# Routed experts: lists of constant pair numbers, and longer rings of fetched and stored rows

### Which function is being tuned?

```
x2     = rmsnorm(hid, ln2_w)                          # 1024 tokens x 256
probs  = softmax(x2 @ gate_w.T)                       # 16 experts
top_w, top_i = top_k(probs, 4);  top_w /= sum(top_w)
act    = silu(x2 @ w1[e].g) * (x2 @ w1[e].u)          # 176 wide, expert e
routed = sum over the 4 chosen e of top_w * (act @ w2[e])
shared = (silu(x2 @ sg) * (x2 @ su)) @ sh_down        # 352 wide
out    = hid + routed + shared
```

### Which lines change?

**Lists.** `dve_probs` no longer normalises: the four best are found on the exponentials, and the three softmax instructions go to `dve_weights`, behind the lists. The pair's number no longer depends on the place: its high part is a constant per tile of tokens (`hi16`, one small copy on GpSimd), its low part a constant per partition and rank, and both are offset by 128 tokens so that 0 means an unused row. So four instructions of `dve_places` go, `dve_rows` makes one product and not two, and ACT makes the other (`act_low`). `dve_tokens` takes the token as the number shifted right by two, and gives the unused rows their own place in two further instructions; memory gets 128 padding rows ahead (`PAD`), filled by a third store of SP.

On DVE the four `dve_rows` follow each other directly behind `dve_places`, then `dve_shared` 1 and 2, `dve_tokens`, the last residual, `dve_weights`, `dve_shared` 3, the shared sum and `dve_slot_experts`; the residual of g = 2 goes ahead of the mixture. On TensorE the prefix stands in the middle of the second gate/up, and the four `pe_list` directly behind the third.

**Rings.** Fetched rows lie in a ring of 20 (four tiles of `xg`, eight of `h`, eight of `hT`), with eight semaphores: gather s waits on GpSimd for gather s - 8 to land. Eighteen gathers come ahead of the first scatter; the other 29 are spread over the first 38 scatters. Stored rows lie in a ring of 8, in `acc`, with four semaphores: scatter s waits on GpSimd for scatter s - 4 to land, and ACT for scatter s - 8.

The diff, cut to its core:

```diff
-EARLY_HIGH = {0: (1, 2), 1: (3, 4), 2: (5, 6), 3: (7, 8, 9, 10)}
+EARLY_HIGH = {0: (1, 2), 1: (3,), 2: (4, 5, 6), 3: (7, 8, 9, 10)}
-RING = 8
+RING = 20
+FIRST = 18
+SPREAD = 38
+OUTS = 8
+LANES = 8
+PAD = 128
...
-        ysb = hx[:, 0, 0, :].rearrange("p (b d) -> p b d", b=4)
+        ysb = acc
...
-        RG = [xg[:, i, :] for i in range(4)] + [h[:, i, :] for i in range(RING - 4)]
+        RG = [xg[:, i, :] for i in range(4)] + [h[:, i, :] for i in range(NT)] \
+            + [hT[:, i // 4, i % 4 * D:(i % 4 + 1) * D] for i in range(NT)]
...
+            sp.dma_start(x2d[0:PAD, :], h[:, 0, :]).then_inc(s_xd, 16)
...
         def pool_gather(pool, s):
+            if s >= LANES:
+                pool.wait_ge(s_ga[s % LANES], 16 * (s // LANES))
             if s >= RING:
                 pool.wait_ge(n4.tr, TURNED + s - RING + 1)
...
         def pool_scatter(pool, s):
+            if s == 0:
+                pool.wait_ge(s_rt, RT_DST)
+            elif s >= OUTS // 2:
+                pool.wait_ge(s_sc[s % (OUTS // 2)], 16 * (s // (OUTS // 2)))
             pool.wait_ge(s_oe3, 2 * H3 + s + 1)
...
+            pool.tensor_copy(hi16[:, 0:NT], cst[:, C_VAL:C_VAL + NT]).then_inc(s_ix, 1)
...
-            for s in range(RING + 2):
+            for s in range(FIRST):
                 pool_gather(pool, s)
-            for s in range(SLOTS + 3):
-                if s + RING + 2 < SLOTS:
-                    pool_gather(pool, s + RING + 2)
-                if s >= 3:
-                    pool_scatter(pool, s - 3)
+            due = FIRST
+            for s in range(SLOTS):
+                pool_scatter(pool, s)
+                while due < min(SLOTS, FIRST + -(-(s + 1) * (SLOTS - FIRST) // SPREAD)):
+                    pool_gather(pool, due)
+                    due += 1
...
         def act_slot_out(act, s):
             act.wait_ge(s_dn, SHARES + s + 1)
-            if s >= 4:
-                act.wait_ge(s_sc[s % 4], 16 * (s // 4))
+            if s >= OUTS:
+                act.wait_ge(s_sc[s % (OUTS // 2)], 16 * (s // (OUTS // 2) - 1))
+            elif s == 0:
+                act.wait_ge(s_rt, RT_TOK)
+                act.wait_ge(s_yx, ADDED)
...
+        def act_low(act, k):
+            act.wait_ge(s_rt, RT_POS + 3 * k + 1)
+            act.wait_ge(s_yx, 3)
+            act.activation(Vk[k][:, 1, :, :], Hk[k], ACT.Copy, scale=cst[:, C_VAL + NT + k:C_VAL + NT + k + 1])\
+               .then_inc(s_vl, 1)
...
                 act_silu(act, v)
+                if v in (1, 2):
+                    for k in range(2 * v - 2, 2 * v):
+                        act_low(act, k)
...
         def pe_list(pe, k):
-            pe.wait_ge(s_rt, RT_POS + 4 * k + 4)
+            pe.wait_ge(s_rt, RT_POS + 3 * k + 3)
+            pe.wait_ge(s_vl, k + 2)
...
             pe_gate_up(pe, 0)
-            pe_gate_up(pe, 1)
+            pe_gate_up(pe, 1, (0,))
             pe_prefix(pe)
+            pe_gate_up(pe, 1, (1,))
             pe_down(pe, 0)
             pe_gate_up(pe, 2)
+            for k in range(TOPK):
+                pe_list(pe, k)
             pe_down(pe, 1)
-            pe_list(pe, 0)
             pe_gate_up(pe, 3)
-            pe_list(pe, 1)
             pe_down(pe, 2)
-            pe_list(pe, 2)
-            pe_list(pe, 3)
+            pe_gate_up(pe, 4)
             pe_down(pe, 3)
-            pe_gate_up(pe, 4)
             pe_gate_up(pe, 5)
...
         def dve_probs(dve):
             dve.wait_ge(s_rx, 1)
-            dve.tensor_reduce(sums[:, :], pr[:, :, :], AX.X, ALU.add).then_inc(s_rt, 1)
-            dve.wait_ge(s_rt, 5)
-            dve.reciprocal(sums[:, :], sums[:, :]).then_inc(s_rt, 1)
-            dve.wait_ge(s_rt, 6)
-            dve.tensor_tensor(pr[:, :, :], pr[:, :, :], wide(sums[:, :]), ALU.mult).then_inc(s_rt, 1)
-            dve.wait_ge(s_rt, 7)
...
-            for i, v in enumerate((vhi16, vlo16)):
-                dve.tensor_tensor(Vk[k][:, i, :, :], Hk[k % 2], v[:, k, :].unsqueeze(1).to_broadcast(shape), ALU.mult)\
-                   .then_inc(s_rt, 1)
+            dve.tensor_tensor(Vk[k][:, 0, :, :], Hk[k], hi16[:, 0:NT].unsqueeze(1).to_broadcast(shape), ALU.mult).then_inc(s_rt, 1)
...
         def dve_tokens(dve):
             dve.wait_ge(s_pf, 2 + TOPK)
-            half = prod[:, 448:448 + SLOTS]
-            dve.tensor_tensor(half, LS_PS[:, 0:SLOTS], cst[:, C_DST:C_DST + SLOTS], ALU.add).then_inc(s_rt, 1)
-            dve.wait_ge(s_rt, RT_TOK - 3)
-            dve.tensor_tensor(dst[:, :], LS_PS[:, SLOTS:2 * SLOTS], half, ALU.add).then_inc(s_rt, 1)
+            dve.tensor_copy(trash[:, :], LS_PS[:, 0:SLOTS]).then_inc(s_rt, 1)
             dve.wait_ge(s_rt, RT_TOK - 2)
-            dve.tensor_single_scalar(tok[:, :], dst[:, :], 2, ALU.logical_shift_right).then_inc(s_rt, 1)
+            dve.tensor_tensor(code[:, :], LS_PS[:, SLOTS:2 * SLOTS], trash[:, :], ALU.add).then_inc(s_rt, 1)
             dve.wait_ge(s_rt, RT_TOK - 1)
-            dve.tensor_scalar(tok[:, :], tok[:, :], float(N - 1), None, ALU.min).then_inc(s_rt, 1)
+            dve.tensor_single_scalar(tok[:, :], code[:, :], 2, ALU.logical_shift_right).then_inc(s_rt, 1)
+            dve.scalar_tensor_tensor(trash[:, :], code[:, :], 0.0, cst[:, C_DST:C_DST + SLOTS], ALU.is_equal, ALU.mult).then_inc(s_rt, 1)
+            dve.wait_ge(s_rt, RT_DST - 1)
+            dve.tensor_tensor(dst[:, :], code[:, :], trash[:, :], ALU.add).then_inc(s_rt, 1)
...
             dve_places(dve)
+            for k in range(TOPK):
+                dve_rows(dve, k)
             dve_shared(dve, 1)
-            dve_rows(dve, 0)
-            dve_residual(dve, 2)
-            dve_rows(dve, 1)
-            dve_rows(dve, 2)
             dve_shared(dve, 2)
-            dve_rows(dve, 3)
+            dve_tokens(dve)
+            dve_residual(dve, 3)
+            dve_weights(dve)
             dve_shared(dve, 3)
-            dve_residual(dve, 3)
             dve_shared_out(dve, 0)
             dve_slot_experts(dve)
-            dve_tokens(dve)
-            dve_weights(dve)
```

More of the change, by code:

```diff
@@ L59 @@
 C_LOWB, C_ROW, C_SLOT, C_NUM, C_LOW, C_THR, C_VAL, C_DST, CONSTS = 0, 128, 256, 304, 352, 608, 616, 648, 696
[L60 to L63, removed]
+RT_MASK = 6 + 2 * NT
+RT_POS = RT_MASK + 10 + NT
+RT_TOK = RT_POS + 3 * TOPK + 3
+RT_DST = RT_TOK + 2
+RT_W = RT_DST + 10
+RT_ESL = RT_W + 4
 def decoder_kernel(nc, x_in, tok_in, ctxT_in, wqT_in, wkT_in, wvT_in, woT_in, vec_in, bo_in, ffn_qk_in, ffn_v_in, ffn_o_in,
@@ L1363, in decoder_kernel @@
         row = sb("row", [P, NT, TOPK], I32)
-        val = sb("val", [P, NT, TOPK], I32)
-        vhi = sb("vhi", [P, NT, TOPK], I32)
-        row16, pb16, vhi16, vlo16 = (sb(n, [P, TOPK, NT], BF16) for n in ("row16", "pb16", "vhi16", "vlo16"))
+        row16, pb16 = (sb(n, [P, TOPK, NT], BF16) for n in ("row16", "pb16"))
+        hi16 = sb("hi16", [P, 2 * NT], BF16)
+        code = sb("code", [P, SLOTS], I32)
+        trash = sb("trash", [P, SLOTS])
         wkk = sb("wkk", [P, NT, TOPK])
@@ L1389, in decoder_kernel @@
               for k in range(TOPK)]
-        Hk = [prod[:, i * NT * SLOTS // 2:(i + 1) * NT * SLOTS // 2].bitcast(BF16).rearrange("p (s t) -> p s t", t=NT)
-              for i in range(2)]
+        Hk = [diag[:, i, :, :].rearrange("p k n -> p (k n)")[:, 0:NT * SLOTS // 2].bitcast(BF16).rearrange("p (s t) -> p s t", t=NT)
+              for i in range(TOPK)]
         index16 = xg[:, :, :].rearrange("p a d -> p (a d)").bitcast(BF16)
@@ L1420, in decoder_kernel @@
         s_yx = sem("s_yx")
-        DONE, TURNED, SHARES, ADDED, STORED = 16, 4, 2 * SC, 8, 32
-        s_ga = [sem(f"s_ga{i}") for i in range(RING)]
-        s_sc = [sem(f"s_sc{i}") for i in range(4)]
+        DONE, TURNED, SHARES, ADDED, STORED = 16, 4, 2 * SC, 8, 48
+        s_ga = [sem(f"s_ga{i}") for i in range(LANES)]
+        s_sc = [sem(f"s_sc{i}") for i in range(OUTS // 2)]
+        s_vl = s_bqs
         s_ta = sem("s_ta")
@@ L1460, in sp_moe @@
             sp_expert(sp, 3, GROUPS[3])
-            for b in range(4):
-                sp.wait_ge(s_sc[b], 16 * ((SLOTS - 1 - b) // 4 + 1))
-            view = yb[0:TOPK * N, :].rearrange("(g t p k) d -> g p t (k d)", g=4, p=P, k=TOPK)
+            for b in range(OUTS // 2):
+                sp.wait_ge(s_sc[b], 16 * ((SLOTS - 1 - b) // (OUTS // 2) + 1))
+            view = yb[TOPK * PAD:TOPK * (PAD + N), :].rearrange("(g t p k) d -> g p t (k d)", g=4, p=P, k=TOPK)
             for g in range(4):
@@ L1548, in act_slot_out @@
             act.wait_ge(s_dn, SHARES + s + 1)
[L1549 to L1551 removed]
+            if s >= OUTS:
[3 more added lines that the diff above has]
+                act.wait_ge(s_yx, ADDED)
+            act.activation(ysb[:, s % OUTS, :], YS_PS[s % 2][:, 0:D], ACT.Copy).then_inc(s_oe3, 1)
         def act_diag(act, g, k):
[L1555 removed]
+            act.wait_ge(s_rt, RT_W)
             act.activation(diag[:, g, k, :], ident[:, :], ACT.Copy, scale=wkk[:, 2 * g + 1, k:k + 1]).then_inc(s_gh, 1)
+        def act_low(act, k):
```

(21 more changed lines are left out.)

52 lines of the change are left out of this document (22 added, 30 removed).

### What did one profiled run look like?

One profiled execution on the slowest core, in us unless ns is written; L12 is line 12 of the kernel. 1 busy time (PEld: TensorE's weight loads), 2 busy tenths in 40 slices (PEclk: granted clock), 3 DMA queues, 4 the chain that ended last, 5 costly groups with the idle time before them and its releaser, 6 DMA issues.

```text
span 639.7 us, 13377 instructions
## 1 busy us (share of the span) xinstructions
PE 600.3 (94%) x4039; PEld 523.1 (82%) x4049; DVE 444.9 (70%) x1159; ACT 350.9 (55%) x1120; POOL 315.5 (49%) x399
## 2 busy tenths in 40 slices
PE   7788888999898999999999999997999999998997
PEld 4677676799778999999999999996888887787874
DVE  4695788878857777777777777776698874444324
ACT  2567887643466756666657666664642444443320
POOL 7888886201634333333333333325203787777740
PEclk9899999999999999999999999999999999999899
DMA  5998830040000201010010202050661622233328
GB/s 174 222 164 214 155 47 2 1 154 2 0 1 1 68 2 66 0 49 16 5 61 0 66 0 66 0 174 3 154 183 29 209 84 99 100 107 99 109 68 318
DMA packets 27985, 52.36 MB, mean 82 GB/s; under 512 B 4235, under 2 KB 16011, under 8 KB 27851
## 3 DMA queue, kind: packets, MB, share of 16 engines
q1 hardware_dynamic: 22371, 38.79, 22.7%
q0 software_dynamic: 4512, 12.33, 5.9%
q10 hardware_dynamic: 1056, 0.66, 0.6%
HBM read 39.31 MB, written 12.45 MB: 81 GB/s over the span
## 4 chain that ended last, share of the span: by engine, by line
PE 67%; POOL 11%; DVE 7%; DMA 5%; issue 5%; ACT 3%; another core or an unknown queue 1%; SPq 1%; ACTq 0%; POOLq 0%; DVEq 0%
PE bank L228 46%; POOL yb L1491 3%; PE bank L1134 3%; PE bank L1683 3%; DMA yb<-hx,dst 2%; PE bank L1219 2%; PE bank L1126 2%; POOL xg L1486 2%; DMA hx<-yb 2%; PE bank L499 2%; POOL p L620 2%; PE bank L1611 2%; POOL h L1486 1%; PE bank L515 1%; DMA x<-in 1%
## 5 line engine op out<-in xcount | busy, mean ns | idle before, releaser
L273 POOL TENSOR_TENSOR p_sb<-p_sb,prec 128x256 f32<-128x256 f32 (+1 forms) x128 | 62.1, 506 | 165.7 <-DVE prec L267 165.7
L610 ACT ACTIVATE p<-bank,nmax 128x256 f32<-128x256 f32 (+1 forms) x128 | 52.5, 425 | 20.3 <-DVE nmax L602 19.7
L620 POOL TENSOR_TENSOR p<-p,rec 128x512 f32<-128x512 f32 x48 | 50.1, 1052 | 16.7 <-DVE rec L615 16.4
L1491 POOL DMA_INDIRECT yb<-hx,dst x47 | 48.3, 1028 | 18.9 <-issue 11.0
L228 PE MATMUL bank<-hTh,w3h 128*128 128x512 f32 x128 | 52.8, 413 | 1.9 <-DVE hTl L222 1.9
L228 PE MATMUL bank<-hTh,w3l 128*128 128x512 f32 x128 | 50.5, 394 | 0.0
L228 PE MATMUL bank<-G,xTh 128*128 x188 | 50.3, 350 | 0.0
L228 PE MATMUL bank<-hTl,w3h 128*128 128x512 f32 x128 | 50.0, 391 | 0.0
L1551 ACT ACTIVATE hx<-bank 128x256 f32<-128x256 f32 x47 | 18.0, 384 | 58.2 <-DMA yb<-hx,dst 47.0
L1683 PE MATMUL bank<-wd,hx 88*128 x188 | 50.0, 389 | 0.0
L260 ACT ACTIVATE p_sb<-bank,nmax 128x256 f32<-128x256 f32 x64 | 30.4, 475 | 28.1 <-DVE nmax L253 28.1
(11 more groups left out here) (266 smaller groups left out, 2074.9 us busy)
## 6 DMA issues: line engine op xcount, KB each, us to landing
Gf<-in SPq DMA_DIRECT2D x16, 352.0 KB, 4.8
qk<-staged SPq DMA_DIRECT2D x36, 128.0 KB, 5.7
staged<-qk SPq DMA_DIRECT2D x8, 512.0 KB, 7.9
w<-in SPq DMA_DIRECT2D x16, 256.0 KB, 3.5
wd<-in SPq DMA_DIRECT2D x1, 2816.0 KB
wv<-in SPq DMA_DIRECT2D x9, 256.0 KB, 3.6
wo<-in SPq DMA_DIRECT2D x9, 256.0 KB, 2.8
hx<-yb SPq DMA_DIRECT2D x2, 1024.0 KB, 10.3
```

Of the source, the lines that this page charges most:

```text
L273: pool.tensor_tensor(p, p, r.to_broadcast(p.shape), ALU.mult).then_inc(u.pn, 1)
L610: act.activation(job.probs(n % 2)[:, k, :], job.scores()[:, k, :], ACT.Exp, bias=nmax1[:, n % 2, i:i + 1], accum_out=sums1[:, n % 2, i:i + ...
L620: pool.tensor_tensor(p, p, rec1[:, n % 2, job.stats].unsqueeze(2).to_broadcast(p.shape), ALU.mult)\
L1491: pool.indirect_dma_start(yb[:, :], bass.IndirectOffsetOnAxis(ap=dst[:, s:s + 1], axis=0), ysb[:, s % 4, :], None)\
```

### How long did it take before?

| what | us |
|---|---|
| runs of the kernel: median, lowest, highest (of 3) | 638.48, 637.43, 642.37 |
| profiled execution: span from first to last instruction (the page gives no other time of it) | 639.7 |
| busy over the span: PE, DVE, ACT, POOL | 600.3, 444.9, 350.9, 315.5 |
| 47 gathers (two destinations), line 1486: 24 of them | 25.1 busy, 1.047 each |
| 47 scatters, line 1491 | 48.3 busy, 1.028 each |

### What was expected?

GpSimd was taken to bound the slots: from a start at 482.4, 93 issues of 1.285 us plus disturbance put the last scatter at 607.7, a gain of 11.4 us, 627.1 us on the median's scale; range 624.0 to 632.8.

### Did it help?

Change in run time: -1.3%.

The changed kernel ran in 633.03 us (median of 4 runs, 629.74 to 634.55) beside 638.12 for the kernel before (4 runs, 637.43 to 642.37). The estimated ratio of the two is 0.987, with a 95% interval of 0.9833 to 0.9908: 8.3 us of 638, between 5.9 and 10.7. The bare quotient of the two medians is 0.992 (5.1 us), and the lowest runs are 7.7 us apart. The forecast was a gain of 11.4 and 627.1 us, with a range from 624.0 to 632.8. The median lies 0.2 above that range; the ratio, on the median that the forecast started from (0.987 x 638.48 = 630.2), lies inside. The direction and the mechanism came as forecast, the size did not.

What follows compares the result with a forecast made beforehand.

Steps and rivals of the forecast that it cites:

- The lists: Routing: list ready at 481.5 instead of 488.75, so GpSimd's first gather starts at 482.4, 7.2 us earlier.
- The rings: Slots: met waits on GpSimd cost nothing, and ACT no longer waits for scatters (47.0 us before).
- the sum: End of slots: GpSimd, never idle from 482.4, issues its last scatter at 607.7, a gain of 11.4 us.
- The second rival: GpSimd's start: gathers still begin at 489.64, only idle time at the end goes; gain 4.5 us, chance 0.07.
- Slots still start at 498.1: zero gained there: TensorE before the slots: same work, already full, so the slots' start does not move; 0 us.
- The predicted time: Whole kernel: 628.3 us for the profiled execution, 627.1 us on the median's scale.
- GpSimd slowed by DVE: Gathers beside DVE's two-SBUF-input work run slower, up to 529.5; gain only 4.5 us, 635.2 us; chance 0.16.
- the old worst pace: GpSimd's six issues from 504.21 to 514.74, 1.755 us each, assumed held from 482.4 to 529.5.
- Half of such an instruction lost by every issue: GpSimd up to 529.5: each issue could lose 0.44 of DVE's 0.88 us, making 634.5 instead of 628.3 us.
- The list is not what GpSimd waits for: GpSimd's start: a late third store or another wait holds gathers at 489.64; 635.2 us, chance 0.07.
- Four scatters in flight: GpSimd's scatter wait stops gathers behind it; loses from landings of 9.6 us, span 702 at 15.0; chance 0.04.

Runs made afterwards that it cites:

- lists only: The changed kernel with the old rings (8 fetched rows, 4 stored rows) put back: 639.55 us, ratio 0.9976.
- the version in two pairs: The changed kernel with half a gate/up (six products) between the second and third list product on TensorE: 634.37 us, ratio 0.991.
- the run with one input: The version with earlier gathers, slot weight splits subtracting a PSUM operand, one place earlier on DVE; low parts of experts 3 to 15 left out: one run, 634.70 us.
- a down stage between: Two versions of the changed kernel, a down stage between list products two and three: 635.64 us, ratio 0.9907; with two weight splits also early, 636.85 us, 0.9921.
- rings only: The kernel before with the new rings and its old lists: 640.67 us, ratio 1.0005.
- the version with earlier gathers: The version in two pairs, later gathers spread over 34 scatters instead of 38, ACT's five late weight parts two steps later: 634.07 us, ratio 0.9885.

### Why was the prediction right, and where its size was off?

**The lists: right.** 7.2 us were forecast, 7.3 came (25.11 to 17.80), and the same in every execution with this order. The steps on the way hold too: four ranks took 4.53 us of DVE (forecast 4.55), and the list products ended 16.2 us behind T0 (forecast 480.7, also 16.2).

**The rings: right.** ACT's 47.0 us of waiting for scatters are gone, a met wait on GpSimd costs nothing, and GpSimd ran from the first gather to the last scatter in 126.2 us, where the sum had 125.3. What I did not see is how far the parts need each other. The lists alone stop at the ring of 8 behind their eighth gather. The second rival prices the rings alone at 4.5 us; their trace has 4.6 against the same execution of before, and their times show none of it.

**"Slots still start at 498.1: zero gained there": wrong, the step that failed.** I moved four list products into one block and counted their time, which is right (5.59 us), but not what a stretch of such small products does to TensorE's clock. It fell to 0.50 behind them in all three executions with this block, and the slots started 1.5 us later (1.2 in lists only). Its price at the end is small: the version in two pairs, in which the clock stayed, has its last scatter at 143.9 beside 144.0, because GpSimd ends there anyway.

**The sum: 11.4 forecast, 8.3 measured.** The forecast last scatter was 607.7, 143.2 behind T0; the two executions have 144.0 and 145.8. So 0.8 to 2.7 us are on the side of the new kernel: the 1.2 us at the end in which GpSimd, with only scatters left, has caught up with TensorE (the sum had it never idle; in two pairs it is 1.2 too), and in the second execution the late weights (TensorE idle 1.8 us). On the side of the old kernel, the execution that I measured against was long: its mixture took 175.2 us, two others 173.3 and 173.5. Against the mean of the three (174.0) the two ends after (mean 165.5) are 8.5 us sooner, near the 8.3 of the ratio. All three are on the long side: the fastest runs of the kernel before had spans of 635.5 to 635.7, which leaves at most 171.5 us for their mixture unless T0 came sooner there than in any profile (464.2). By the same reckoning the fastest run after (627.9) leaves 163.7.

**The predicted time.** 627.1 is the median of before less 11.4. The 1.8 us around the span, which the prediction did not know, cancel in it: the profiled execution of before was at about 641.5, 3.0 us above the median and not 1.2, the same execution after would have been 630.1, and 630.1 less 3.0 is 627.1 again. The profiled execution after took 634.44, 4.3 above 630.1: 0.7 of that is the mixture, and 3.6 is T0, 468.1 here and 464.5 in that of before. T0 is not the change: the kernel before had 468.85 and 466.19 as well, and the version with two pairs, the same code up to there, 464.39.

**The rivals.** *GpSimd slowed by DVE* had the cause right: where it put the old worst pace on everything up to 529.5, only 13 issues were long, and the excess was 5.96 us beside 5.86 before. The rule of the Trainium skill (SBUF — State Buffer, Who interferes with whom), that a DVE instruction with two SBUF inputs contends with a GpSimd instruction that reads SBUF, is borne out in kind by the run with one input (5.50 to 1.81 us). Half of such an instruction lost by every issue, which I worked out from it (634.5), is not: in the version that this run is compared with, six of the 14 issues from 509 to 530 were long and the other eight kept 0.97 to 0.99. Which of the two began first decided it: there an issue that found the subtraction running lost about the rest of it, and one that had begun earlier lost nothing. *The list is not what GpSimd waits for* was wrong, since the first gather follows `dst` on DVE (485.90). *Four scatters in flight* was wrong: landings stayed at 4.3 us at most, and no issue waited for one.

**Open.** Why the clock falls in some executions and not in others of the same order. In one block it fell three times of three; in two pairs once of two in the same order (and again in the version with one SBUF input); with a down stage between, once of two; in the order of before in none of four. The spaced versions kept the clock where T0 was 464.2 and 464.4 and lost it where T0 was 467.3 to 468.5, where the clock had also been lower ahead of T0 (last section). So what ran ahead may bear on it, but the kernel before kept it at 468.85, and lists only lost it at 464.57. Open too is why rings only ends sooner in its trace and not in its times; beside the 171.5 us or less that the fastest runs of before leave, its 170.57 is little sooner.

### What carries over to other kernels?

Ask of a profile that a forecast starts from whether it is a usual execution, and count from a point behind the part that varies: here 1.2 of the 3 us too many lay in the old execution. Where two engines are nearly tied, as here, undoing one of two waits was worth little until the other went too, and the floor is the slower engine's start plus its number of issues. An order that gathers many small products on TensorE can have a second price beside their time, the clock behind them; here it cost 1.7 us of TensorE's time.

### What did the runs show of the hardware that was not expected?

- 32 products of 94 columns in a row, 5.59 us, were followed by a granted clock of 0.50 at 486 to 488 us though TensorE was busy without a pause; the list products themselves took 2.8 us for 16 at either level. The second pair of the version with earlier gathers, by the clock in its row, ran at 0.50 (2.79 us, above), and 16 took 2.82 where the clock stayed:

```profile
481.70:484.40 2.70, 2.70 (x17) 2.31 (x16) 0.69 (x1) 2.64 (x4) 0.00 (x0) 0.50 0.03 6
```

- Where the second input of DVE's subtraction lay decided how long an indirect issue on GpSimd took that began, from 509 to 530 us, while the subtraction ran: 1.4 to 1.7 us with both inputs in SBUF, 0.95 to 0.99 with one.
- Ahead of the mixture the same code took 464.2 to 468.9 us, and T0 goes with the granted clock. Added up to T0, what the clock lacks to 1.00 is 5.1 us in the four executions with T0 at 464.2 to 464.6, 6.8 at 465.3, 8.5 from 466.2 to 468.1, and 10.2 at 468.5 and 468.9. A part of it, first in the changed kernel, then in the version with two pairs:

```profile
445.00:455.00 10.00, 7.87 (x43) 7.67 (x44) 4.89 (x14) 3.30 (x10) 3.37 (x5) 0.66 0.09 21
```

```profile
445.00:455.00 10.00, 9.13 (x62) 8.90 (x64) 4.71 (x10) 4.78 (x15) 3.58 (x7) 0.83 0.32 72
```
